# Expert 0 of a routed FFN: single transposes, counts summed on VectorE, thin matmuls moved between chunks

### Which function is being tuned?

```python
u2 = layernorm(h)                                  # 512 x 192
route_prob = softmax(u2 @ Ws + bs)                 # 9 experts
p, routes = max(route_prob), argmax(route_prob)
out[e] = gelu(u2 @ W1[e] + b1[e]) @ W2[e] + b2[e]  # 192 -> 768 -> 192
final = where(routes == 0, out[0], p * out[routes] + (1 - p) * out[0])
h = h + final
```

### What does the change do?

Each row block gets two transposes; ScalarE copies the low 64 channels to the other half of the partitions. The ranks take one matmul within the row blocks, and another one counts each row block; VectorE sums these counts over the blocks. The matmuls of the totals go. The order of the thin matmuls and the chunks is another, and the first down projection waits for each GELU by itself.

```diff
-TOTALS = RANKS + TILES * NR
-TOKS = TOTALS + NR
+COUNTS = RANKS + TILES * NR
+TOKS = COUNTS + TILES * NR
...
# ScalarE, after the copy of the logits
+            for half in range(2):
+                act.wait_ge(u2T_ready[half], 2)
+                act.activation(uT[KB:P, 1, HALF[half]], uT[0:KB, 1, HALF[half]], ACT.Copy).then_inc(u2T_doubled, 1)
...
# VectorE
-                dve.tensor_copy(uT[:, 1, HALF[half]], ps[:, bank, HALF[0]]).then_inc(u2T_ready[half], 1)
+                dve.tensor_copy(uT[0:KB, 1, HALF[half]], ps[0:KB, bank, HALF[0]]).then_inc(u2T_ready[half], 1)
...
             dve.wait_ge(ranks_ready, 1)
-            link(dve.tensor_tensor(cnt[:], rank_rows, oh[:, :, 1:NE], ALU.mult))
+            link(dve.tensor_copy(earlier[:, 1], count_rows[:, 0]))
+            for i in range(1, TILES):
+                link(dve.tensor_tensor(earlier[:, i + 1], earlier[:, i], count_rows[:, i], ALU.add))
+            link(dve.tensor_copy(cnt[:, 0], rank_rows[:, 0]))
+            link(dve.tensor_tensor(cnt[:, 1:], rank_rows[:, 1:], earlier[:, 1:TILES], ALU.add))
+            link(dve.tensor_tensor(cnt[:], cnt[:], oh[:, :, 1:NE], ALU.mult))
             link(dve.tensor_reduce(rank[:], cnt[:], AX.X, ALU.add))
...
-            link(dve.tensor_scalar(tot[:], tot_rows, 1.0 / P, None, ALU.mult))
+            link(dve.tensor_scalar(tot[:], earlier[:, TILES], 1.0 / P, None, ALU.mult))
...
# TensorE
-            turn(u2_ready, (slice(0, P),), ((4, 5), (6, 7)), u2_turned, doubled=True)
+            turn(u2_ready, (slice(0, P), slice(P, D)), ((4, 5), (6, 7)), u2_turned, fill=True)
...
             def hidden0_low(g):
+                pe.wait_ge(u2T_doubled, 2)
...
             def down0(i):
-                if i == 0:
-                    pe.wait_ge(gelu0_ready, FC)
...
                 for f in range(FC):
+                    if i == 0:
+                        pe.wait_ge(gelu0_ready, f + 1)
...
-            for f in range(1, FC):
-                hidden0_high(f)
+            hidden0_high(1)
+            hidden0_high(2)
             pe.wait_ge(choice_ready, 1)
             chosen = oh[:, :, 1:NE]
-            ranks = ps[:, 4, RANKS:RANKS + TILES * NR].rearrange("p (t e) -> p t e", e=NR)
-            mm(ranks, before, chosen, start=True, stop=False, skip_group_check=True)
-            for i in range(1, TILES):
-                last = mm(ranks[:, i:], ones[:], chosen[:, 0:TILES - i], start=False, stop=(i == TILES - 1),
-                          skip_group_check=True)
-            last.then_inc(ranks_ready, 1)
+            mm(ps[:, 4, RANKS:RANKS + TILES * NR].rearrange("p (t e) -> p t e", e=NR), before, chosen,
+               start=True, stop=True, skip_group_check=True)
+            mm(ps[:, 4, COUNTS:COUNTS + TILES * NR].rearrange("p (t e) -> p t e", e=NR), ones[:], chosen,
+               start=True, stop=True, skip_group_check=True).then_inc(ranks_ready, 1)
+            hidden0_high(3)
             hidden0_low(0)
             pe.wait_ge(shares_ready, 1)
             pe.transpose(ps[:, 5, P:2 * P], coef[:].rearrange("p t e -> p (t e)"), ident).then_inc(shares_turned, 1)
-            hidden0_low(1)
+            hidden0_high(4)
             for i in range(TILES):
                 pe.wait_ge(slots_ready, i + 2)
-                mm(ps[:, 4, TOKS:TOKS + NR], pos1[:, i], tile1[:, i], start=(i == 0), stop=(i == TILES - 1),
-                   skip_group_check=True)
-            for i in range(TILES):
-                last = mm(ps[:, 4, TOTALS:TOTALS + NR], ones[:], chosen[:, i], start=(i == 0), stop=(i == TILES - 1),
+                last = mm(ps[:, 4, TOKS:TOKS + NR], pos1[:, i], tile1[:, i], start=(i == 0), stop=(i == TILES - 1),
                           skip_group_check=True)
             last.then_inc(slot_tokens_ready, 1)
+            hidden0_high(5)
+            hidden0_low(1)
             hidden0_low(2)
```

More of the change, by code:

```diff
@@ L178, in vit_tower @@
         cnt = sb("cnt", [P, TILES, NR])
+        earlier = sb("earlier", [P, TILES + 1, NR])
         tot = sb("tot", [P, NR])
@@ L292, in vit_tower @@
         u2T_ready = [sem(f"u2T_ready{i}") for i in range(2)]
+        u2T_doubled = sem("u2T_doubled")
         logits_projected = sem("logits_projected")
@@ L883, in _ @@
             rank_rows = ps[:, 4, RANKS:RANKS + TILES * NR].rearrange("p (t e) -> p t e", e=NR)
-            tot_rows = ps[:, 4, TOTALS:TOTALS + NR]
+            count_rows = ps[:, 4, COUNTS:COUNTS + TILES * NR].rearrange("p (t e) -> p t e", e=NR)
             def wide_r(a):
@@ L1098, in _, with turn @@
             keep_warm(WARM[2], 6)
[L1100 to L1105, removed]
+            def turn(produced, parts, banks, turned, fill=False):
                 for i in range(TILES):
@@ L1111, in turn @@
                                             u[:, i, cols], ident)
-                    if doubled:
-                        last = turn_low(banks[i // 2][1], i % 2 * P, u[:, i, P:D])
                     if i % 2:
                         last.then_inc(turned, 1)
-                    if doubled:
+                    if fill:
                         dummy(0, P)
```

### Where does the old version spend its time?

How to read it: one execution, slowest core, us unless ns; L and a number is a source line. 1 busy time by engine, 2 the same in 40 slices (tenths; PEclk the granted TensorE clock), 3 DMA queues, 4 the chain that set the end, 5 groups by cost and what they waited for, 6 DMA issues and landing times.

```text
span 142.1 us, 2316 instructions
## 1 busy us (share of the span) xinstructions
PE 130.5 (92%) x832; PEld 97.6 (69%) x832; DVE 71.0 (50%) x222; ACT 55.6 (39%) x133; POOL 43.1 (30%) x54
## 2 busy tenths in 40 slices
PE   6979999996999999879999999799999999999950
PEld 3146776543545667779656456699999999999950
DVE  1378870777368869995841532616633320331130
ACT  4155542207259996047421029300171344314400
POOL 2000013850006249900000000876175445530250
PEclk9999999999999999999999999789999999999999
DMA  4999999999999999100030000236273120010010
GB/s 68 390 417 414 353 289 267 331 332 331 319 317 307 303 297 285 43 0 5 0 111 0 0 0 0 60 89 110 81 170 59 34 50 24 30 28 4 4 31 18
DMA packets 11830, 21.21 MB, mean 149 GB/s; under 512 B 1672, under 2 KB 7226, under 8 KB 11818
## 3 DMA queue, kind: packets, MB, share of 16 engines
q1 hardware_dynamic: 10522, 18.95, 42.2%
q0 software_dynamic: 1152, 1.93, 6.7%
q10 hardware_dynamic: 144, 0.17, 0.9%
HBM read 19.51 MB, written 1.97 MB: 151 GB/s over the span
## 4 chain that ended last, share of the span: by engine, by line
PE 70%; ACT 9%; DVE 8%; DMA 4%; issue 4%; POOL 1%; SPq 1%; DVEq 0%; POOLq 0%
PE ps L1281 11%; PE ps L1268 8%; PE ps L1054 7%; PE ps L1253 7%; PE ps L1272 5%; DMA arena<-wtok_dram 4%; PE ps L1016 4%; PE ps L1128 4%; PE ps L1236 4%; PE ps L1059 4%; DVE arena L827 3%; PE ps L1206 3%; PE ps L1242 2%; PE ps L1231 1%; DVE arena L744 1%
## 5 line engine op out<-in xcount | busy, mean ns | idle before, releaser
L666 ACT ACTIVATE arena<-ps,b 128x128 f32<-128x128 f32 x48 | 13.2, 375 | 30.5 <-PE ps L1272 30.5
L1059 PE MATMUL ps<-ones,mean 128*128 128x512 f32 (+2 forms) x40 | 16.2, 528 | 1.4 <-POOL mean L419 1.4
L476 POOL DMA_INDIRECT arena<-expert_rows,tok_u x8 | 7.9, 983 | 30.6 <-DVE tok_u L912 28.5
L1281 PE MATMUL ps<-w,arena 128*128 128x192 f32 x96 | 17.0, 328 | 0.0
L985 DVE SCALAR_TENSOR_TENSOR arena<-ps,arena 128x192 f32<-128x192 f32 x8 | 3.3, 418 | 25.3 <-PE ps L1281 25.3
L1281 PEld LDWEIGHTS ps<-w,arena 128*128 128x128 f32 x96 | 15.4, 190 | 0.2
L744 DVE SCALAR_TENSOR_TENSOR arena<-arena,vec 128x192 f32<-128x192 f32 (+1 forms) x31 | 12.7, 419 | 3.2 <-ACT arena L549 2.4
L1054 PEld LDWEIGHTS ps<-arena 128*128 128x128 f32 (+1 forms) x64 | 10.3, 190 | 5.1 <-DVE arena L744 3.3
L491 POOL DMA_INDIRECT out<-arena,tok_w x8 | 8.0, 1000 | 17.8 <-DVE arena L985 14.1
L1054 PE MATMUL ps<-arena 128*128 128x193 f32 (+1 forms) x64 | 12.2, 337 | 1.2 <-DVE arena L744 1.1
L1059 PEld LDWEIGHTS ps<-ones,mean 128*128 128x128 f32 x40 | 7.3, 208 | 7.0 <-issue 4.7
(11 more groups left out here) (194 smaller groups left out, 206.7 us busy)
## 6 DMA issues: line engine op xcount, KB each, us to landing
w<-w_dram SPq DMA_DIRECT2D x9, 576.0 KB, 12.7
w1a<-w1a_dram SPq DMA_DIRECT2D x9, 384.0 KB, 10.0
arena<-wtok_dram SPq DMA_DIRECT2D x7, 480.0 KB, 8.1
w1b<-w1b_dram SPq DMA_DIRECT2D x18, 96.0 KB, 10.8
arena<-xT_dram SPq DMA_DIRECT2D x3, 512.0 KB, 7.6
win<-win_dram SPq DMA_DIRECT2D x1, 676.5 KB, 14.2
token_base<-h SPq DMA_DIRECT2D x4, 96.5 KB, 2.3
expert_rows<-u SPq DMA_DIRECT2D x1, 384.0 KB, 2.6
```

The lines of the kernel that those rows point to most:

```text
L666: last = act.activation(hT[:, j % 2, f * P:(f + 1) * P], ps[:, l1_bank(j, f), l1_cols(f)], ACT.Gelu, bias=bias[:, f:f + 1])
L1059: mm(ps[:, bank, 0:n], mean[:], ones[:, 0:1].to_broadcast([P, n]), start=True, stop=True)
L1281: last = mm(ps[:, 4 + j % 2, 0:D], hT[:, j % 2, f * P:(f + 1) * P], w2[:, expert(j), f], start=(f == 0), stop=(f == FC - 1))
```

### How long did it take before?

| what | value |
| --- | --- |
| median of 3 runs | 145.52 us |
| the profiled execution: its time, its span | 144.02 us, 142.1 us |
| TensorE matmul busy | 130.5 us (92% of the span) |
| VectorE, ScalarE, GpSimd busy | 71.0, 55.6, 43.1 us |
| chain that ended last | TensorE 70%, ScalarE 9%, VectorE 8% |
| lines of that chain: L1253, L1236, L1242 | 7%, 4%, 2% |

### What was expected?

TensorE was taken to bound the stretch from the turning to the end of expert 0; 1.44 + 1.3 + 0.5 + 1.95 = 5.2 us off 145.52 gave 140.3 us. Predicted: 140.4 us, 8 times in 10 between 139.3 and 142.6 us.

### Did it help?

Run time went down by 4.8%.

The changed kernel takes 138.41 us (median of 4, 138.22 to 141.50) against 145.53 us for the kernel before (median of 4, 144.88 to 148.42). The ratio is 0.9521, with a 95% interval of 0.9478 to 0.9564; the comparison leaves out executions disturbed by a lower clock, among them the one at 141.50 us. The profiled execution took 138.22 us, with a span of 136.3 us against 142.1 us.

What follows compares the result with a forecast made beforehand.

Steps and rivals of the forecast that it cites:

- Transposes: Turning of the normalised rows: removing the doubled low transpose saves 0.36 us in each of four row blocks, 1.44 us.
- Router and wait: Router: fewer thin matmuls save 1.3 us net; before the first down projection, a shorter wait for the last GELU saves 0.5 us.
- VectorE, ScalarE and the gathers: VectorE's six small operations (some 1.3 us) fit idle time, ScalarE's copy costs nothing, row gathers start earlier.
- The clock over the down tiles: First two down tiles: low spell after clustered thin matmuls and the wait most likely goes, 1.95 us back; if it stays, 142.3 us.
- The way to slower that the forecast named: Thinly used TensorE keeps the old low spell, adds two of 1.95 us in turning and router: 146.2 us; slower 0.04.
- The starting point: Whole kernel: the summed gain of 5.2 us was taken off 145.52 us, giving 140.3 us.

### Why the forecast had the direction and missed the time

The main cause of the faster time is less work and less waiting of TensorE on the path, 3.9 us, and the end of a half-clock spell, 1.75 us: in the profiled execution of the kernel before, TensorE's granted clock was 0.50 over most of expert 0's first two down tiles, and in that of the changed kernel 1.00. In the two profiled executions this is all: 144.02 to 138.22 us is 5.80 us, of which 2.23 us lie in the turning (the transposes ahead of the router), 1.70 us between the router's first matmuls and the first down projection, 1.75 us in the first two down tiles, and 0.13 us ahead of the change. The medians lie 7.1 us apart; the 1.3 us more come from which executions the medians are (the last point below).

- **Transposes: right in kind, the term that was mis-sized.** The forecast charged the removed low transposes at 0.36 us each, 1.44 us, and left the filling matmul at its old 0.42 us. The stage gained 2.23 us. Behind the removed transpose the weight load of the filling matmul, which only keeps TensorE busy, had come after 0.17 us of idle time in every row block; without it that matmul takes 0.22 us. The kernel before with these transposes alone has a span of 139.9 us against 142.1 us, and the changed kernel with the doubled transposes put back takes 140.58 us at the lowest against 138.22 us. These missing 0.8 us are most of the distance from the range's low end, 139.3 us, to the measured 138.41 us.
- **Router and wait: right in sum, by misses that cancel.** Forecast were 1.3 us for thin matmuls and 0.5 us of the wait for GELU; the stage gained 1.70 us. The thin matmuls that shift the counts, those of the totals and those of the list of tokens took 2.53 us of the chain (0.65, 0.89 and 0.99 us); the counts and the list take 1.01 us (0.22 and 0.79 us) now, 1.52 us less. The wait shrank less than forecast, from 0.77 to 0.60 us by the timeline. The kernel before with the new order alone shows why: it idles 1.06 us there, 0.60 us ahead of the bias matmuls and 0.46 us behind them. The wait for each GELU takes away the second part; the first comes with the new order, and the forecast did not count it.
- **VectorE, ScalarE and the gathers: right.** VectorE's six more operations ended at 79.5 us, the list of tokens ran on TensorE from 81.14 us without a gap in the chain, and the first row gather started at 83.03 us in place of 88.74 us, far ahead of its use. ScalarE's copies of the low channels were done at 75.76 us, and the first low matmuls came at 78.97 us.
- **The clock over the down tiles: right that the spell goes, its reason right in part.** The forecast put the spell down to a cluster of thin matmuls and the wait together, at 1.95 us; its end gave 1.75 us. With seven thin matmuls put back between the chunks, none of six executions has a time that fits the spell. With the wait made 1.16 us longer, two of ten have such a time, and the traced one had no spell after 1.76 us of idle time. With the order of the change alone in the kernel before, and all twelve thin matmuls kept, the down tiles took 4.17 us in place of 5.85 us, and twelve executions had 142.27 to 142.55 us or 145.52 to 145.70 us, none the 143.7 to 144.2 us that was the most frequent level before (15 of 44). So the placing ends the spell: where TensorE before had thin matmuls, one low pair and the bias matmuls for the last 4.3 us, a high chunk of 0.96 us and a second low pair now come between. With the order of before put back into the changed kernel the down tiles took 5.78 us again in the traced one of four executions; the other three have times without the spell. So the order of before can bring the spell and need not. Which of its moves counts stays open, and so does whether the idle time, which the new order splits in two, has a part in it.
- **The way to slower that the forecast named, more low clock for want of the transposes: not seen.** The granted clock was 1.00 from 70 to 90 us in the changed kernel, and from 71 to 87 us in the kernel before with the transposes alone.
- **The starting point: the other step that failed.** The forecast took its rows from an execution of 144.02 us and subtracted their sum from a median of 145.52 us, as if the 1.5 us between them were fixed. The time before depends on where the clock falls in an execution: 44 later ones lie between 142.19 and 149.03 us, at granted clocks of 0.994 to 0.942. Subtracted from 144.02 us, the forecast sum of 5.2 us gives 138.8 us. Of the 2.0 us between the forecast 140.4 us and the measured 138.41 us, 0.6 us are the sum (5.2 against 5.80 us) and most of the rest is this. That the executions at 145.5 us had their low clock in the mixer (the stage ahead of the FFN) is argued, not shown by a trace of theirs: later ones lie at 145.4 to 145.7 us at 0.962 to 0.974, 3.2 to 3.5 us above the lowest level, and the three traced executions of the changed kernel and its variants that lie 3.2 to 3.6 us above their lowest had it there.

The same holds for the result. The 7.1 us between the medians are more than the change is worth in like executions. At the lowest levels, 142.19 and 138.22 us, it is worth 4.0 us; against an execution of before with the spell over the down tiles 5.8 us. When the changed kernel was timed again, five of six executions lay at 141.50 to 141.82 us, at granted clocks of 0.963 to 0.965 (the profiled one of them had the half clock in the mixer), and its median of 141.55 us stood against 144.88 us. Whether the change has any effect on how often the clock falls in the mixer was not tried.

### What carries over to other kernels?

Price a small matmul together with the instruction behind it: here a half-width transpose of 0.36 us also cost the next matmul 0.20 us. Where the clock falls behind a wait, try thin and half-height matmuls between full ones, with full ones near the end of the stretch; here that ended the spell. Before subtracting a sum from a median, compare the profiled execution's own time with that median, and list the executions one by one: where levels of the same kernel lie 2 to 3 us apart, as here, look for where the clock fell.

### What did the runs show of the hardware?

- The granted clock had two values in the stretches that matter: 1.00, the 2.4 GHz level, and 0.50, the 1.2 GHz level (from about 90.4 to 93.8 us in the kernel before; 0.77 or 0.66 over a longer window is a mean of both). The same kernel had the low one in different places or not at all: the changed kernel was at 1.00 in the mixer at 64 to 66 us in one execution (138.22 us) and at 0.50 in another (141.82 us). The Trainium skill, "TensorE: Matmul & The Clock Gate", Part 1, gives the gate two states, half rate and full rate, and states that its window runs freely and is not reset when the kernel starts, so that the change of clock comes at different points in different runs. The traces agree with the two levels and the different points; that a free-running window is the reason, no run here shows.
- In the kernel before, a half-width matmul writing to the other half of the array's columns had its weight load after 0.20 us of idle time, and the full-width load behind it came after 0.17 us more; without it the loads followed one another without a gap, that of the low transpose at the first 64 columns among them. The column position alone is not the reason, as eight loads of the router at four column positions ran without a gap (0.16 us in all).
- Filling an idle wait of 0.77 us with a matmul that took 1.06 us of the chain did not make the kernel measurably faster (ratio 0.9955, 0.9848 to 1.0061), though the profiled execution had the full clock over the down tiles. Giving TensorE the same work in another order made it faster by about 0.9% (0.9913, 0.9872 to 0.9955); the two intervals overlap, so that the one is better than the other is not shown.
